# Moving the difference matmul ahead of values and projections in TensorE's order, in the attention of a hybrid layer

### Which function is being tuned?

```python
q, k, v = proj(Wq, bq), proj(Wk, bk), proj(Wv, bv)
scores = einsum('bhqd,bhkd->bhqk', q, k) / sqrt(hd)
truth  = sigmoid(truth_gate) * norm(k, axis=-1) * 0.01
logp   = log_softmax(scores)
balance = sigmoid(balance_gate) * (-sum(exp(logp) * logp) / log(S) * 0.1)
order   = sigmoid(order_gate) * (arange(S) / S * 0.05)
justice = sigmoid(justice_gate) * ((scores.mean(-1) - scores) * 0.1)
harmony = sigmoid(harmony_gate) * (-abs(scores[..., 1:] - scores[..., :-1]).mean(-1) * 0.1)
attn = softmax(scores - truth + balance + order + justice + harmony)
out  = einsum('bhqk,bhkd->bhqd', attn, v)
x    = x + out @ Wo.T + bo
```

### What does the change do?

In each step of TensorE's program the difference matmul of tile n is issued right behind the score matmul of tile n + 2, and no longer at the end of the step behind weighting and projections. No other engine's program changes.

```diff
                         if 0 <= m < NS:
                             probability(m)
                         if n + 2 < NS:
                             score(n + 2)
+                        if n < NS:
+                            difference(n)
 
                         if m >= 2 and m % 2 == 0 and (m < GT or m % GT != 2):
                             if m >= GT and m % GT == 4:
                                 weigh(m - 4)
                             weigh(m - 2)
                         projections(g, i)
-                        if n < NS:
-                            difference(n)
```

### Where does the old version spend its time?

One profiled execution on the slowest core, in us unless ns is written; L12 is line 12 of the kernel. 1 busy time (PEld: TensorE's weight loads), 2 busy tenths in 40 slices (PEclk: granted clock), 3 DMA queues, 4 the chain that ended last, 5 costly groups with the idle time before them and its releaser, 6 DMA issues. The chain is left out here.

```text
span 1887.5 us, 19570 instructions
## 1 busy us (share of the span) xinstructions
PE 1586.2 (84%) x6352; PEld 1008.5 (53%) x6352; DVE 1184.5 (63%) x2179; ACT 875.2 (46%) x1796; POOL 385.2 (20%) x299
## 2 busy tenths in 40 slices
PE   0148889989999989988899999778787788899998
PEld 0124333333334333332688888557565556788886
DVE  6946776677777676683354554777677677444453
ACT  3615665666666666675121121463746555122211
POOL 3611112111211111110010110544343444010110
PEclk9988778989999999999899999889888889999999
DMA  7773344344433444440710000000000000500000
GB/s 242 239 169 50 52 73 51 51 51 73 52 51 51 74 56 52 56 62 1 296 44 0 1 1 1 1 1 0 1 1 1 1 1 1 206 23 1 23 23 23
DMA packets 53541, 101.64 MB, mean 54 GB/s; under 512 B 4908, under 2 KB 17964, under 8 KB 53440
## 3 DMA queue, kind: packets, MB, share of 16 engines
q1 hardware_dynamic: 53440, 100.40, 25.3%
HBM read 48.59 MB, written 13.63 MB: 33 GB/s over the span
## 5 line engine op out<-in xcount | busy, mean ns | idle before, releaser
L1061 PE MATMUL bank<-ffn_nH,ffn_wf 128*128 128x512 f32 x768 | 301.5, 393 | 12.2 <-DMA ffn_wf<-ffn_q 12.2
L1061 PE MATMUL bank<-ffn_nL,ffn_wf 128*128 128x512 f32 x768 | 301.2, 392 | 0.0
L1120 ACT ACTIVATE ffn_sg<-bank,col 128x512 f32<-128x512 f32 x96 | 66.2, 690 | 408.8 <-PE bank L1061 408.8
L1151 DVE SCALAR_TENSOR_TENSOR ffn_h<-bank,col,ffn_sg 128x512 f32<-128x512 f32 x96 | 72.1, 751 | 272.5 <-PE bank L1061 272.5
L557 PE MATMUL bank<-att_Ds,att_Qs 96*128 96x512 f32 x256 | 170.5, 666 | 63.7 <-ACT bank L742 41.1
L917 DVE SCALAR_TENSOR_TENSOR att_E<-bank,att_nmax,att_E 128x512 f32<-128x512 f32 x256 | 190.2, 743 | 38.4 <-ACT att_E L737 37.8
L770 ACT ACTIVATE att_PT<-bank,coef 128x512 f32<-128x512 f32 x256 | 174.4, 683 | 50.8 <-PE bank L574 50.3
L844 DVE TENSOR_REDUCE att_nmax<-bank 128x1 f32<-128x512 f32 x256 | 174.1, 680 | 31.5 <-PE bank L547 31.1
L737 ACT ACTIVATE att_E<-bank,att_nmax 128x512 f32<-128x512 f32 x256 | 174.6, 682 | 40.5 <-DVE att_nmax L844 40.5
L1061 PEld LDWEIGHTS bank<-ffn_nH,ffn_wf 128*128 128x128 f32 x768 | 145.6, 190 | 43.1 <-DMA ffn_wf<-ffn_q 12.8
L1061 PEld LDWEIGHTS bank<-ffn_nL,ffn_wf 128*128 128x128 f32 x768 | 145.7, 190 | 30.4
(11 more groups left out here) (153 smaller groups left out, 3106.6 us busy)
## 6 DMA issues: line engine op xcount, KB each, us to landing
ffn_wf<-ffn_q SPq DMA_DIRECT2D x24, 768.0 KB, 11.8
att_Ks<-att_tmp SPq DMA_DIRECT2D x48, 256.0 KB, 9.8
att_Qs<-att_tmp SPq DMA_DIRECT2D x48, 256.0 KB, 5.6
att_Ds<-att_tmp SPq DMA_DIRECT2D x48, 256.0 KB, 14.0
ffn_q<-setup_q SPq DMA_DIRECT2D x12, 768.0 KB, 4.3
X<-x SPq DMA_DIRECT2D x8, 1024.0 KB, 15.6
out<-X SPq DMA_DIRECT2D x16, 256.0 KB, 2.1
setup_stage<-w_gate SPq DMA_DIRECT2D x12, 256.0 KB, 3.0
```

What stands on the lines that cost most here:

```text
L1061: mm = pe.matmul(bank[2 * j + i % 2][:, :], w[:, k, :], part[:, k, :], start=(k == 0 and part is ph["nH"]), stop=(k == KT - 1 and part is ...
```

### How fast was the old version?

| | before |
|---|---|
| time, median of 3 runs (lowest to highest) | 1901.19 us (1896.21 to 1904.54) |
| the profiled execution: its own time, its span | 1889.23 us, 1887.5 us |
| busy over the span: TensorE, VectorE, ScalarE, GpSimd | 84%, 63%, 46%, 20% |
| 500 to 600 us (attention) | TensorE 89.89 us, VectorE 71.31, ScalarE 63.69, granted TensorE clock 0.95 |
| 200 to 300 us (attention) | TensorE 90.22 us, VectorE 67.01, ScalarE 63.68, granted TensorE clock 0.77 |

### What did the forecast say?

TensorE was taken as busy nine tenths of each attention tile, its 55 us of waits for the shared bank all there was to win. Net 1.3 us lost in 16 groups, 21 us, took 1901 to 1921 us, between 1885 and 1942.

### Did it help?

Slower: a run takes 6.4% more time than it did.

| | before | after |
|---|---|---|
| time, median of 4 runs (lowest to highest) | 1898.96 us (1896.21 to 1904.54) | 2022.51 us (2018.22 to 2024.36) |
| span of the profiled execution | 1887.5 us | 2019.8 us |
| 12 groups of the attention (the third to the fourteenth) | 555.7 us, granted clock 0.92 | 664.0 us, granted clock 0.82 |

The ratio is 1.0643 (95% interval 1.0611 to 1.0676): slower by 6.4%, some 123 us, outside the range of 1885 to 1942 us. The spans differ by more, 132.3 us, because the profiled execution before (1889.23 us) lies 10 us under the median of its runs.

What follows compares the result with a forecast made beforehand.

Steps and rivals of the forecast that it cites:

- the sum over the previous tile is late anyway: At a group's first and fifth tile, filler stops hiding the difference matmul's wait: 1.0 and 0.9 us lost.
- Net 1.3 us a group: Attention stage: 1.0 and 0.9 us lost at two tiles, less an estimated 0.6 won; over 16 groups 21 us.
- the waits that were to go away: Waits on sums late only because the difference matmul stood behind filler: estimated 0.6 of 3.5 us idle time per group.
- the waits that the sum took as staying: TensorE's idle time per group, 3.5 us, of which only 0.6 was to go; query and key projection's waits stay.
- the way to a faster kernel, 1874 us: Attention: VectorE and ScalarE work ahead until late sums aren't late; half of 55 us gone; chance of faster 0.2.

### Why was the prediction wrong: the direction held, the waits were under-counted and the clock was left out?

**The cause of the measured loss.** The kernel got 123 us slower (1898.96 to 2022.51 us) for two reasons that hang together. TensorE idles longer in the attention, 125.6 us instead of 69.6, because the weighting and projection matmuls no longer stand ahead of a difference matmul whose bank isn't free yet. And these waits drop TensorE's granted clock to its lower level: 294.7 us of the stage instead of 131.0, which by estimate (half of the added time in which TensorE wasn't idle) makes the same matmuls 75.9 us longer. With most of the waits filled by matmuls of zeros the time at the lower clock was back at that of the kernel before (7.7 us a group, after 19.6), and the kernel took 1973.48 us, faster by 49 us (44 by the ratios to the kernel before) with more work. With five such matmuls put where TensorE doesn't wait it took 2060.15 us at 22.2 us a group; with the same five inside waits, 1996.10 us at 12.5.

**That the change costs where the sum over the previous tile is late anyway: right.** The forecast was a wait grown by the weighting that no longer hides it, at a group's first and fifth tile (steps 0 and 4), by 1.0 and 0.9 us. Measured: 0.90 to 2.12 us at the first, 0 to 0.83 us at the fifth. At the first it is VectorE that is late, held by the query projection: with that read behind the sum, and nothing else changed, this wait went from 2.12 us to 0. At the fifth the trace shows ScalarE's read of the key projection ahead of the exponential that VectorE waits for; this wasn't tested. With the new order at these two tiles only, the kernel took 1960.56 us, 65 us above the kernel before.

**"Net 1.3 us a group": mis-sized, 3.8 us.** Two tiles were worked out from the timeline (1.9 us lost) and the other fourteen were given an estimated gain of 0.6 us. The two tiles lost 2.0 us, and the waits that were to go away did so, 0.31, 0.34 and 0.30 us in steps 7, 10 and 13, which is more than the 0.6. But the waits that the sum took as staying grew, by 0.25 us in step 3 and 0.09 in step 5. New ones came in steps 6, 9, 11 and 14 (0.38, 0.44, 0.45 and 0.31 us), and that of the probability matmul for ScalarE grew from 0.5 to 1.3 us a group. These terms, some 2.7 us a group, the sum put at nothing. The stage's added idle time alone, 56.0 us, would have taken the kernel to 1955 us, past the upper bound of 1942. With the old order put back at the first and fifth tile the kernel still took 1988.75 us, with waits of 0.67, 0.37, 0.45 and 0.31 us in those four steps. Which operation holds ScalarE or VectorE in each of the small new waits wasn't taken apart.

**That VectorE and ScalarE, getting each difference a filler earlier, work ahead (the way to a faster kernel, 1874 us): it doesn't carry.** ScalarE's wait for differences fell from 112.6 to 11.0 us, but its next instruction, the exponential of the probabilities, needs the first matmul of TensorE's next step, and there it waited 207.7 us instead of 35.5. The reader wasn't short of the difference; it was short of the matmul behind the filler.

**The sum had no term for the clock: the step that missed most.** The prediction costed each matmul at its present length. In the ninth group two difference matmuls waited 1.68 and 0.91 us within 3 us, and at 577.6 us the granted clock went from 1.00 to 0.50; a weighting pair took 1.07 us where it had taken 0.62 in the group's first step. The added time at the lower clock cost 75.9 us of the stage's 127.7, by the estimate above. In all, 3.8 us more idle time a group came with 11.9 us more at the lower clock. Half of that is 6.0 us, so 9.8 us together, against 9.0 measured; 0.9 us of the added idle time lies in the slow stretches, where nothing is slowed. The Trainium skill, "TensorE: Matmul & The Clock Gate", section "A second HAM failure mode: psum-queue depth-cycling", tells of a kernel whose short idles between groups of matmuls, with PSUM banks in turn, made the clock swing between its two levels, paid for in throughput. The trace here agrees in the swing between 1.00 and 0.50 behind short waits (0.3 to 2.1 us ahead of the difference matmuls), 0.82 of full clock on average against 0.92; here the waits are for one bank that successive tiles share.

The clock's price isn't proportional to the wait. The new order at two tiles only added 1.9 us of idle time a group and 7.9 us of low clock; taking 2.1 us of idle time out at the first tile alone (by VectorE's later read of the query projection) gave no low clock back (20.5 us against 19.6): in each group the clock now fell behind the difference matmul of step 3 or 4. In the kernel before it fell too, mostly behind that of step 7, where the waits are small (0.68 us in step 5, 0.31 in step 7); why is open. What ends a slow stretch, and why some are several times as long as others, stays open.

### What carries over to other kernels?

In an in-order queue, independent work ahead of a waiting instruction is what hides the wait. Before you move it behind that instruction, go through every step of the period and note when the bank comes free; the steps with large waits in the profile aren't the only ones that can grow one. And where TensorE is the bottleneck, an added idle microsecond may cost more than itself: look for the granted clock of the same stretch, and see whether the slow stretches begin behind waits.

### What did the runs show of the hardware that was not expected?

- In a group where no wait was longer than 2.12 us, the granted clock fell from 2.4 to 1.2 GHz right behind waits of 1.68 and 0.91 us. It came back after 3.4 us, fell again, and then stayed low through 10 us in which TensorE was busy 10.18 of 10.20 us.
- Matmuls of a zero 96 x 64 weight tile, issued in the waits, held the clock up (0.93 in the 12 groups, against 0.82) and made the kernel 49 us faster than without them. Five of them a group put where TensorE doesn't wait left it at 0.81 and made the kernel 38 us slower.
